# Layer 0 of a four-layer block in one plan of sixteen tiles instead of two passes of eight

### Which function is being tuned?

```python
x = x + L0_xattn(layernorm(x), ctx)           # x: 2 x 1024 x 256, ctx: 2 x 77 x 256
x = x + L0_ffn(layernorm(x))
...                                           # layers 1 to 3
def L0_xattn(x, ctx):                         # 16 heads of 64
    q, k, v = heads(x @ Wq), heads(ctx @ Wk), heads(ctx @ Wv)
    dist = clip(arange(77)[None] - arange(1024)[:, None], -16, 16) + 16
    sim = (einsum('bihd,bjhd->bhij', q, k) + einsum('bihd,ijd->bhij', q, rel_k[dist])) * 64 ** -0.5
    attn = softmax(sim)
    out = einsum('bhij,bjhd->bihd', attn, v) + einsum('bhij,ijd->bihd', attn, rel_v[dist])
    return out.reshape(2, 1024, 1024) @ Wo + bo
def L0_ffn(x):                                # 32 routed experts, top 1, and a shared expert
    shared = (silu(x @ sgw) * (x @ suw)) @ sdw
    ...                                       # + the routed experts' part
```

### Which lines change?

The loop over batches is gone. The folded values of both batches are made first, the second into a buffer of its own that lies where the k and v weights and `Wq` transposed lay; the copies for batch 1 into `vT0` wait until the folding of batch 0 has read it. Then one plan of four rounds for each stream covers all sixteen tiles, with the relative-position steps in rounds 0 and 2 of stream 0. VectorE waits for the stores once, at the end.

```diff
 def plan(steps, rounds):
...
-                if step in ("rel", "band") and (s or r):
+                if step in ("rel", "band") and (s or r % ROUNDS):
...
-PLAN = {STEPS1: plan(STEPS1, ROUNDS)}
+PLAN = {STEPS1: plan(STEPS1, B * ROUNDS)}
...
-        wqT0 = keep("wqT0", [P, C0, D])
         kv_weights = offset[0]
         wk0 = keep("wk0", [P, KC, INNER])
         wv0 = keep("wv0", [P, KC, INNER])
+        wqT0 = keep("wqT0", [P, C0, D])
...
-        vo0 = keep("vo0", [P, NCH, D])
+        vo0 = [keep("vo0_0", [P, NCH, D])]
...
+        vo0.append(keep("vo0_1", [P, NCH, D]))
...
             def prep(b):                      # VectorE
                 dve.wait_ge(kq_sb, 11)
+                if b:
+                    dve.wait_ge(prep_ps.sem, prep_ps.at(0, 0, 3 * b))
...
-            with dve.Fori(0, B) as b:
-                link.enter(b, DVE_LINKS1)
+            for b in range(B):
                 prep(b)
-                for f, s, r in order(STEPS1, dict(engine=DV, stats1=ln1a, ...
-                    f(s, r)
-                for s in range(STREAMS):
-                    dve.wait_ge(streams[s].xn_stored, 16 * (b * ROUNDS + ROUNDS))
-            link.leave(B)
+            b = 0
+            for f, s, r in order(STEPS1, dict(engine=DV, stats1=ln1a, ...
+                f(s, r)
+            for s in range(STREAMS):
+                dve.wait_ge(streams[s].xn_stored, 16 * B * ROUNDS)
...
             def rel_scores(s, r):             # TensorE
-                if s or r:
+                if s or r % ROUNDS:
                     return
...
-            with pe.Fori(0, B) as b:
+            for b in range(B):
                 prep(b)
-                for f, s, r in order(STEPS1, dict(engine=PE, apply1=xnT1, ...
-                    f(s, r)
+            b = 0
+            for f, s, r in order(STEPS1, dict(engine=PE, apply1=xnT1, ...
+                f(s, r)
```

More of the change, by code:

```diff
@@ L105, in plan @@
     return found
-POOL_LINKS1 = 16
-DVE_LINKS1 = 78
 ATT = 16
@@ L128 @@
 GROUPS = 4
-PASSES = (B, NB0 // STREAMS, 1, NB3 // MS3)
+PASSES = (1, NB0 // STREAMS, 1, NB3 // MS3)
 ROWS = NB0 * BLK
 NT = B * TILES
-PLAN = {STEPS1: plan(STEPS1, ROUNDS)}
+PLAN = {STEPS1: plan(STEPS1, B * ROUNDS)}
 FLOW2 = 8
@@ L483, in __init__ @@
                 of = list(LANE2.values()).count(s)
-                self.aggr, self.rstd = count("aggr", 4, 0, 6 * of, 0), count("rstd", 4, 0, 2 * of, 0)
-                self.xn, self.xn_stored = count("xn", 4, 0, 6 * of, 0), sem(f"xn_stored{s}")
-                self.xnT_ps, self.xnT = count("xnT_ps", 4, 1, 0, 1), count("xnT", 4, 1, 0, 1)
+                self.aggr, self.rstd = count("aggr", 8, 0, 6 * of, 0), count("rstd", 8, 0, 2 * of, 0)
+                self.xn, self.xn_stored = count("xn", 8, 0, 6 * of, 0), sem(f"xn_stored{s}")
+                self.xnT_ps, self.xnT = count("xnT_ps", 8, 1, 0, 1), count("xnT", 8, 1, 0, 1)
                 if first:
[L489 to L498, removed]
+                    self.q_ps, self.q = count("q_ps", 12, 0, 0, 0), count("q", 12, 0, 0, 0)
+                self.s_ps = count("s_ps", 16, 0, 0, 0)
+                self.p_sub, self.p_exp = count("p_sub", 16, 0, 0, 0), count("p_exp", 8, 0, 3 * of, 0)
+                self.pT_ps, self.pT = count("pT_ps", 12, 0, 0, 0), count("pT", 12, 0, 0, 0)
+                self.o = count("o", 4, 0, 0, 0)
+                self.f_ps, self.f, self.fm = count("f_ps", 4, 1, 0, 2), count("f", 4, 1, 0, 2), count("fm", 4, 1, of, 2)
+                self.y_ps, self.x_new = count("y_ps", 8, 1, 0, 1), count("x_new", 8, 1, 0, 1, start=1)
                 self.in_loaded, self.out_loaded, self.rows_loaded, self.y_out = (
@@ L543, in build @@
         kq_ps, kq_sb = sem("kq_ps"), sem("kq_sb")
-        prep_ps, prep_sb = Count(sem("prep_ps"), (3, 0, 0, 0)), Count(sem("prep_sb"), (3, 0, 0, 0))
+        prep_ps, prep_sb = Count(sem("prep_ps"), (6, 0, 0, 0)), Count(sem("prep_sb"), (6, 0, 0, 0))
         vT_ready = sem("vT_ready")
@@ L631, in _ @@
             sp.dma_start(wq0[:], t["Wq0"].rearrange("(c p) n -> p c n", p=P)).then_inc(loaded["rel"], 16)
-            sp.dma_start(vo0[LAST_CH:LAST_CH + 1, NCH - 1, :], t["bo0"]).then_inc(loaded["rest"], 16)
+            sp.dma_start(vo0[0][LAST_CH:LAST_CH + 1, NCH - 1, :], t["bo0"]).then_inc(loaded["rest"], 16)
             sp.wait_ge(kq_ps, 2)
@@ L641, in _ @@
                 sp.dma_start(dst[:], t[src]).then_inc(loaded["shape"], 16)
+            sp.wait_ge(kq_ps, 10)
+            sp.dma_start(vo0[1][LAST_CH:LAST_CH + 1, NCH - 1, :], t["bo0"]).then_inc(loaded["rest"], 16)
             sp.wait_ge(consts, CONSTS)
@@ L646, in _ @@
                              zeros[:].unsqueeze(1).to_broadcast([P, 8, D])).then_inc(zero_out, 16)
-            with sp.Fori(0, B) as b:
+            for b in range(B):
                 s0 = streams[0]
-                sp.wait_ge(s0.q.sem, s0.q.at(0, b, 5))
+                sp.wait_ge(s0.q.sem, s0.q.at(0, 0, 6 * b + 5))
                 sp.dma_start(rel_dram[0:P * H * EXT].rearrange("(p n) -> p n", p=P),
@@ L663, in _ @@
             for s in range(STREAMS):
-                sp.wait_ge(streams[s].x_new.sem, streams[s].x_new.at(0, B - 1, 4))
+                sp.wait_ge(streams[s].x_new.sem, streams[s].x_new.at(0, 0, 4 * B))
             for s in range(STREAMS):
@@ L778, in xn_store @@
                 pool.dma_start(xn0_dram[bass.ds(tile(b, s, r) * P, P), :], xn[s][:]).then_inc(st.xn_stored, 16)
-            with pool.Fori(0, B) as b:
-                link.enter(b, POOL_LINKS1)
-                for f, s, r in order(STEPS1, dict(engine=PO, stats1=ln1, stats2=ln2, apply2=xn_store)):
-                    f(s, r)
-            link.leave(B)
+            b = 0
+            for f, s, r in order(STEPS1, dict(engine=PO, stats1=ln1, stats2=ln2, apply2=xn_store)):
+                f(s, r)
             def scatter(row, n, tl):
@@ L937, in prep @@
                 for n in range(3):
-                    act.wait_ge(prep_ps.sem, prep_ps.at(0, b, 1 + n))
+                    act.wait_ge(prep_ps.sem, prep_ps.at(0, 0, 3 * b + 1 + n))
                     pair = 1 + n
                     if n < 2:
-                        last = act_copy(vo0[:, 4 * n:4 * n + 4, :].rearrange("p (a g) n -> p a (g n)", a=2), ps[pair][:])
+                        last = act_copy(vo0[b][:, 4 * n:4 * n + 4, :].rearrange("p (a g) n -> p a (g n)", a=2), ps[pair][:])
                     else:
-                        act_copy(vo0[:, 8, :], ps[pair][:, 0, 0:D])
-                        last = act_copy(vo0[0:LAST_CH, 9, :], ps[pair][0:LAST_CH, 0, D:2 * D])
+                        act_copy(vo0[b][:, 8, :], ps[pair][:, 0, 0:D])
+                        last = act_copy(vo0[b][0:LAST_CH, 9, :], ps[pair][0:LAST_CH, 0, D:2 * D])
                     last.then_inc(prep_sb.sem, 1)
@@ L958, in rel_scores @@
             def rel_scores(s, r):
-                if s or r:
+                if s or r % ROUNDS:
                     return
-                st = streams[0]
-                act.wait_ge(st.q_ps.sem, st.q_ps.at(0, b, 1))
+                st, done = streams[0], r // ROUNDS * 6
+                act.wait_ge(st.q_ps.sem, st.q_ps.at(0, 0, done + 1))
                 act_copy(qT0.rearrange("p (a c) n -> p a (c n)", a=2), ps[0][:]).then_inc(st.q.sem, 1)
                 for g in range(4):
-                    act.wait_ge(st.q_ps.sem, st.q_ps.at(0, b, 2 + g))
+                    act.wait_ge(st.q_ps.sem, st.q_ps.at(0, 0, done + 2 + g))
                     for par in range(2):
@@ L1004, in band_T @@
             def band_T(s, r):
-                if s or r:
+                if s or r % ROUNDS:
                     return
                 st = streams[0]
-                act.wait_ge(st.q_ps.sem, st.q_ps.at(0, b, 6))
+                act.wait_ge(st.q_ps.sem, st.q_ps.at(0, 0, r // ROUNDS * 6 + 6))
                 act_copy(bandT[:].rearrange("p c n -> p (c n)"), ps[0][:, 0, :]).then_inc(st.q.sem, 1)
@@ L1020, in gate_act @@
                 nc.scalar.activation(hid[s][:, 0, :], ps[s][:, 0, :], ACT.Silu).then_inc(st.f.sem, 1)
-            with act.Fori(0, B) as b:
+            for b in range(B):
                 prep(b)
-                for f, s, r in order(STEPS1, dict(engine=AC, apply1=xnT1, rel=rel_scores, half0=exp0, half1=exp1,
-                                                  pT0=pT0, pT1=pT1,
-                                                  band=band_T, apply2=xnT2, gate_up=gate_tanh)):
-                    f(s, r)
+            b = 0
+            for f, s, r in order(STEPS1, dict(engine=AC, apply1=xnT1, rel=rel_scores, half0=exp0, half1=exp1, pT0=pT0, pT1=pT1,
+                                              band=band_T, apply2=xnT2, gate_up=gate_tanh)):
+                f(s, r)
             for s in range(STREAMS):
-                act.wait_ge(streams[s].x_new.sem, streams[s].x_new.at(0, B - 1, 4))
+                act.wait_ge(streams[s].x_new.sem, streams[s].x_new.at(0, 0, 4 * B))
             for kc in range(KC):
@@ L1163, in ln_stats @@
```

(67 more changed lines are left out.)

### What does the profiler show before the change?

How to read it: one execution, slowest core, us unless ns; L and a number is a source line. 1 busy time by engine, 2 the same in 40 slices (tenths; PEclk the granted TensorE clock), 3 DMA queues, 4 the chain that set the end, 5 groups by cost and what they waited for, 6 DMA issues and landing times.

```text
span 1726.7 us, 29452 instructions
## 1 busy us (share of the span) xinstructions
PE 1510.1 (87%) x11160; PEld 1370.5 (79%) x11160; DVE 713.0 (41%) x1436; ACT 546.5 (32%) x997; POOL 629.4 (36%) x999
## 2 busy tenths in 40 slices
PE   6789877993699999959999999989199999999994
PEld 6578855882699999848888888878199999999993
DVE  2458327555122212355777676677511111111113
ACT  3222122120222222126665755524022222222220
POOL 2010100113544444363556455344234444444440
PEclk9789978996799999969999999979599999999997
DMA  9210011005877765200000000000302402042004
GB/s 330 99 49 1 14 54 39 10 13 179 313 260 257 257 199 183 76 18 1 1 10 7 5 4 5 1 1 22 155 19 97 165 24 96 21 165 95 21 15 152
DMA packets 84691, 148.35 MB, mean 86 GB/s; under 512 B 32251, under 2 KB 67520, under 8 KB 77571
## 3 DMA queue, kind: packets, MB, share of 16 engines
q0 software_dynamic: 32256, 98.11, 16.6%
q1 hardware_dynamic: 52354, 49.15, 8.7%
HBM read 237.19 MB, written 32.15 MB: 156 GB/s over the span
## 4 chain that ended last, share of the span: by engine, by line
PE 74%; DVE 11%; DMA 5%; issue 4%; POOL 3%; ACT 2%; DVEq 0%; SPq 0%; POOLq 0%; ACTq 0%
PE banks L2057 17%; PE banks L1770 13%; PE banks L2066 8%; PE banks L1778 6%; PE banks L1937 6%; PE banks L1761 3%; PE banks L1923 3%; PE banks L1897 2%; PE banks L1955 2%; PE banks L1910 2%; PE banks L1986 2%; DVE mx L1205 1%; PE banks L1879 1%; POOL xn L848 1%; PE banks L1975 1%
## 5 line engine op out<-in xcount | busy, mean ns | idle before, releaser
L2057 PE MATMUL banks<-x_inT,w_in 128*128 128x128 f32 x2560 | 293.0, 277 | 0.8 <-DMA w_in<-w_in,load_now 0.7
L2057 PEld LDWEIGHTS banks<-x_inT,w_in 128*128 128x128 f32 x2560 | 289.7, 193 | 2.1 <-DMA w_in<-w_in,load_now 0.9
L1770 PE MATMUL banks<-xnT,w_in 128*128 128x128 f32 x1536 | 175.7, 277 | 0.0
L1770 PEld LDWEIGHTS banks<-xnT,w_in 128*128 128x128 f32 x1536 | 174.0, 193 | 0.4
L1582 DVE TENSOR_TENSOR hid<-banks,act 128x512 f32<-128x512 f32 x80 | 55.4, 692 | 282.7 <-ACT act L1137 282.7
L2066 PE MATMUL banks<-w_out,hid 128*128 128x256 f32 x640 | 141.4, 379 | 0.0
L910 ACT ACTIVATE xnT<-banks 128x256 f32<-128x256 f32 x208 | 74.3, 385 | 197.1 <-PE banks L1661 128.3
L910 ACT ACTIVATE probsT<-banks 128x512 f32<-128x512 f32 (+4 forms) x210 | 99.4, 502 | 106.7 <-PE banks L1725 52.1
L2066 PEld LDWEIGHTS banks<-w_out,hid 128*128 128x128 f32 x640 | 120.1, 190 | 15.5
L848 POOL TENSOR_SCALAR xn<-x_all,mean_var,rstd 128x256 f32<-128x256 f32 x96 | 127.9, 1332 | 10.1
L764 POOL TENSOR_SCALAR rstd<-mean_var 128x1 f32<-128x1 f32 x32 | 7.0, 220 | 315.5 <-DVE mean_var L1170 315.4
(11 more groups left out here) (265 smaller groups left out, 2593.2 us busy)
## 6 DMA issues: line engine op xcount, KB each, us to landing
sorted_dram<-zeros SPq DMA_DIRECT2D x6, 1024.0 KB, 10.2
xn<-sorted_dram SPq DMA_DIRECT2D x48, 128.0 KB, 4.6
y_dram<-qT SPq DMA_DIRECT2D x48, 128.0 KB, 3.0
xn_dram<-xn POOLq DMA_DIRECT2D x32, 128.0 KB, 2.0
rows<-y_dram SPq DMA_DIRECT2D x8, 512.0 KB, 7.3
rel_dram<-rel_q SPq DMA_DIRECT2D x2, 1632.0 KB, 6.2
band_dram<-rel_q SPq DMA_DIRECT2D x2, 1264.0 KB, 4.4
x_all<-x SPq DMA_DIRECT2D x2, 1024.0 KB, 9.6
```

The costliest lines, as they stand in the source:

```text
L1770: last = mm(ps[s][:, a, f * P:f * P + P], w[:, kc, f * P:f * P + P], xnT[s][:, kc, :], start=kc == 0, stop=kc == KC - 1)
L2057: last = mm(ps[2 * s + 1 - n][:, a, f * BLK:(f + 1) * BLK], w_in3[s][:, a, kc, at:at + P], x_inT[s][:, kc, :], start=kc == 0, stop=kc == K ...
```

### How long did it take before?

| What | Value |
| --- | --- |
| Median of three runs | 1723.74 us (1718.49 to 1730.4) |
| The profiled execution | 1728.34 us, its span 1726.7 us |
| TensorE busy over the span | 1510.1 us (87%) |
| VectorE, ScalarE, GpSimd busy | 713.0, 546.5, 629.4 us |
| Chain that ended last, by engine | PE 74%, DVE 11%, DMA 5%, issue 4%, POOL 3%, ACT 2% |
| Mean granted clock of TensorE | 0.926 of full speed |
| `rel_dram`, `band_dram`, issue to landing | 6.2 and 4.4 us |
| Layer 0, tiles of batch 0 | 43.95 to about 211 us of the span |
| Layer 0, tiles of batch 1 | about 230 to 397 us |

### What did the forecast say?

TensorE was taken to bound the steady part of layer 0; about 4.9 us from the seam and 8.5 us from the ramp, together 13 us off 1723.7, gave 1711 us, with 1697 to 1724 eight times in ten.

### What happened to the run time?

Change in run time: -0.74%.

The kernel after takes 1716.03 us (median of eight runs, 1707.98 to 1717.68) against 1727.25 us before (eight runs of the same comparison, 1718.49 to 1734.65). The ratio is 0.9926, with a 95% interval of 0.9899 to 0.9953. The profiled execution of after has a span of 1713.7 us, that of before 1726.7 us; of these 13.0 us, 12.9 lie in layer 0.

The account below looks back on a forecast made before the run.

Parts of the forecast that it names:

- The seam: Layer 0, between its two batches: TensorE's 8.2 us stand goes, 3.33 us of copies stay; about 4.9 us gained.
- The ramp: Layer 0, 260 to 300 us: FFN tails fill TensorE's idle time and slow clock; half counted, about 8.5 us gained.
- half stays: Layer 0, 260 to 300 us: only about 8.5 us counted as gained, much of the standing expected to remain.
- The way to end slower: Batch 1's biased scores: VectorE waits early, delaying other streams; some 12 us new standing outweigh 4.9, about 1731 us.

### Why was the prediction right, and where its reasons were not?

The forecast was 13 us off 1723.7, so 1711 us; the change measured 11.2 us, from 1727.25 to 1716.03. The total came out, and both of its terms came near in part for other reasons than those given.

The main cause: layer 0 no longer stops between the batches. In the profiled executions it ends 12.9 us earlier (397.28 to 384.37 us). With the loop over batches only written out, it ends 5.85 us earlier; with both folds ahead and the old order run twice, 5.80 us earlier; with one order over both batches, 12.9. So about 7.1 us come from letting batch 1 start before batch 0 has ended. Of the 5.8 us that all three share, 1.8 are a DRAM write that was slow in the one profiled execution of before (third point below), and about 4 come with the loop's end, whether the fold is moved or not. Moving the fold alone bought nothing measurable; the kernel with the written-out loop and the one with folds ahead took 1717.82 and 1719.93 us against 1725.9 before. This split rests on one profiled execution of each kernel. The timed runs allow it, but would not give it alone: their intervals overlap (0.9932 to 0.9968 and 0.9940 to 0.9984, and 0.9899 to 0.9953 for the whole change), and behind layer 0 the same code took between 1322.6 and 1329.8 us in the profiled executions.

**The seam, forecast at 4.9 us.** The sum was a stand of TensorE of 8.2 us taken away, 3.33 us of copies still to be paid ahead of the tiles, and a fold that costs the same in either place. In the trace the query projection of batch 0's first tile moved from 43.95 to 56.63 us, 12.7 us later, and the seam, from batch 0's last down projection to batch 1's first query projection, shrank from 20.3 to 2.5 us, 17.8 us less: 5.1 us net, as forecast. What failed is the reason, which was that moving the copies and the fold takes the stand away. With both moved and the old order run twice, TensorE still stood 4.1 us (220.44 to 224.58) and the net was 1.7 us; the other 3.4 us came with the one order over both batches. And 3.69 us of the 8.2 were VectorE standing for no other engine between its last residual and its copies; they disappeared when the loop was written out with the fold left in place (TensorE then stood 4.6 us). Of the 3.69 us, 3.01 are a single piece between two register instructions of the loop's own line, with two instruction fetches as the only DMA packets in it; the written-out loop has none there. The Trainium skill, page "Runtime: NRT & Kernel Launch", section "Instruction fetch mechanics", says that a taken branch to code outside the fetched window forces a fetch before execution goes on; the trace is in line with that, with 3.01 us here, but whose fetches the two packets are it does not show.

**The ramp, forecast at 8.5 us, half of 17.** The 17 us were TensorE's idle time and slow clock from 260 to 300 us, behind the biased scores of batch 1's first tile. From these scores to the tile's band product it went from 33.4 to 28.6 us, so 4.8 us came back where 8.5 were forecast. From the tile's query projection to its band product it went from 60.1 to 51.2 us, 8.9 us less; that this is near 8.5 is luck, since the other 4.1 us lie ahead of the stretch that was counted. The tiles behind it then took 2.0 us longer and those of batch 0 0.9 us less. The mechanism was not the one named, either: the FFN tails of streams 1 to 3 were to fill the ramp, but the last down projection of batch 0 ends at 222.57 us and the ramp begins at 225.09. Three things make the 8.9 us:

- 4.8 us are softmax work of another stream's tile, done ahead. In after both halves of its scores and its normalisation lie between 219.79 and 241.5 us, ahead of the biased scores at 247.62. Before, only one half came ahead. So VectorE has one half and one normalisation less to do behind the biased scores. With the old order run twice it has them still, and the 33.4 us stayed.
- 2.3 us lie between the query projection and the write of the bias (14.9 us before, 12.6 after), 2.1 of them in the four groups of eight bias matmuls, between which TensorE waits about 1 us for ScalarE: 0.97, 1.52, 1.74 and 1.74 us before, 0.97 us each after. That is the clock: over this stretch the granted clock was 0.74 on the mean before and 1.00 after. Before, too, it was still 1.00 (2.4 GHz) from 229.4 to 235 us; it fell inside the chain, to 0.50 (1.2 GHz) from 240 to 246, and in after only behind the last group. Why it fell sooner stays open. The stand of 8 us and the fold ahead of the chain do not settle it: in the kernel with the bias chain at its measured price in the plan the chain came straight behind dense work (busy 14.5 of 15 us at 1.00 from 240 to 255), and its last two groups took 1.74 us. The Trainium skill, page "TensorE: Matmul & The Clock Gate", section "What's actually happening", says that the clock's default is the throttled one and that activity releases it; these rows agree so far as the clock is 1.00 behind dense matmuls and falls in the pauses of the chain.
- 1.8 us are a shorter trip of the bias through DRAM, 9.9 in place of 11.8 us. The write of `rel_dram` took 7.2 us that once and 5.3 to 5.6 us in the ten other writes of the six traces, before's own batch 0 among them. Why stays open, so 1.8 of the 12.9 us may be that one execution's.

The rows of the second and third point, before and after: the last group from the timeline, the write from the chain of waits.

```profile
243.30 1.74 PE L1685 MATMUL banks<-relk_ext,probsT 64*128 64x204 f32 x8 [1.02 <-ACT rel_q L910]
246.03 7.22 DMA rel_dram<-rel_q
```

```profile
235.74 0.97 PE L1685 MATMUL banks<-relk_ext,probsT 64*128 64x204 f32 x8 [1.02 <-ACT rel_q L909]
237.70 5.27 DMA rel_dram<-rel_q
```

**Why half stays.** The forecast said that the standing stays because engines keep their order and because the plan prices the bias chain without its trips. Much does stay: with batch 1's bias chain left out layer 0 ended 30.6 us earlier, at a ratio of 0.9755 to before, although TensorE's own work in the chain is only about 11 us by an estimate from its rows at the full clock. Some 20 us remain for waits in that chain and a slower clock; that the fixed order is what keeps them was not tested by itself. The price does bear on it: with the measured prices in the plan the FFN tails of streams 1 to 3 ran inside the chain, and all of batch 1 but its last tile cost TensorE 13.9 us of waits, where the whole of batch 1 cost 18.4 us in the kernel after. But layer 0 ended 11.2 us later (1721.94 us, ratio 0.9974), because the other streams overtook stream 0 and its last tile ran alone for 32.4 us at the end, with 11.0 us of waits and a slow clock. That price does not turn the waits into time saved. Whether another order could was not tried.

**The way to end slower** was VectorE standing for the bias with residuals and gates behind it. It stood, 11.87 us for an exponential that ScalarE took behind its copies for the bias and 6.11 us for the bias, but everything of batch 0 was already done by then, so nothing that TensorE needed for batch 0 was held up.

### What carries over to other kernels?

Before work is moved out of a seam, write out the loop alone: here that ended layer 0 as early (5.85 us) as moving the fold with the old order (5.80 us), which only shifted the fold's price to the start (12.7 us). Moving it pays when it lets the next batch's independent steps go ahead of the seam; look in the timeline for which steps really came ahead, since here it was one tile's softmax and not the FFN. A plan with truer prices for one stream can be worse, if it leaves that stream's last tile alone at the end.

### What did the runs show of the hardware that was not expected?

At a loop's turn VectorE stood 3.69 us, 3.01 of them in one piece with instruction fetches as the only DMA packets in it; written out, the same steps followed each other without a stand. Groups of eight matmuls with a wait of 1 us for ScalarE between them took 0.97 us each as long as the clock was high, and 1.74 us at the low clock: it fell after the first group in before, after the second in the kernel with the bias chain at its measured price, and only after the fourth in the kernel after. This made one stretch 2.1 us shorter with no change to its instructions.
